# Summing the halves of three weight matrices by adding DMAs in place of VectorE, in a gated graph network kernel

## What was changed

The load of each weight from HBM now brings only the first 256 columns (256 KB in place of 512 KB for w3, w4 and w5). When a first half has landed, GpSimd issues a DMA that reads the second half from HBM and adds it to the first in SBUF. VectorE's sums of w4 and w5, and its two passes for w3 - w4, are replaced by one subtraction of the summed w4 from the summed w3. The bias loads come behind the three adding DMAs on GpSimd. The buffer `w5_sum` (2 KB per partition) is gone, and w4 and w5 are transposed from where they were loaded.

```diff
-        w5_sum = sb("w5_sum", [P, DT, D])
...
-        w_in = {"w3": v_sb, "w4": r_sb, "w5": z_sb,
-                "u3": change[:, 0, :].rearrange("p (t d) -> p t d", t=DT),
-                "u5": change[:, 1, :].rearrange("p (t d) -> p t d", t=DT)}
-        w_sum = {"w4": rh[:, 0, :].rearrange("p (t d) -> p t d", t=DT),
-                 "w3": rh[:, 1, :].rearrange("p (t d) -> p t d", t=DT),
-                 "w5": w5_sum[:, :, :]}
-        w_nat = {**w_sum, "u3": w_in["u3"], "u5": w_in["u5"]}
+        def square(t, half_of):
+            return t[:, half_of, :].rearrange("p (t d) -> p t d", t=DT)
+
+        w_in = {"w3": square(v_sb, 0), "w4": square(r_sb, 0), "w5": square(z_sb, 0),
+                "u3": square(change, 0), "u5": square(change, 1)}
+        w_change = square(rh, 1)
+        w_nat = {**w_in, "w3": w_change}
...
             for w, src in (("u3", u3_w), ("w4", w4_w), ("w3", w3_w), ("w5", w5_w), ("u5", u5_w)):
-                sp.dma_start(w_in[w][:, :, :], src.rearrange("(t p) i -> p t i", p=P)).then_inc(w_loaded[w], 16)
+                sp.dma_start(w_in[w], src.rearrange("(t p) i -> p t i", p=P)[:, :, 0:D]).then_inc(w_loaded[w], 16)
...
-            pool.wait_ge(adj_loaded[1], 16)
+            for w, src in (("w4", w4_w), ("w3", w3_w), ("w5", w5_w)):
+                pool.wait_ge(w_loaded[w], 16)
+                pool.dma_start(w_in[w], src.rearrange("(t p) i -> p t i", p=P)[:, :, D:2 * D],
+                               accum_op=ALU.add).then_inc(w_summed[w], 16)
             for i, src in enumerate((w3_b, w4_b, w5_b, u3_b, u5_b)):
                 pool.dma_start(bias_in[:, i, :], src.rearrange("(t p) -> p t", p=P),
...
-                if w in w_sum:
-                    pe.wait_ge(w_added, 1 + list(w_sum).index(w))
+                if w in ("w4", "w5"):
+                    pe.wait_ge(w_summed[w], 16)
+                elif w == "w3":
+                    pe.wait_ge(w_change_ready, 1)
                 else:
                     pe.wait_ge(w_loaded[w], 16)
...
-            def add_difference():
-
-                dve.wait_ge(w_loaded["w3"], 16)
-                dve.wait_ge(w_added, 1)
-                nc.vector.tensor_tensor(w_sum["w3"], w_in["w3"][:, :, 0:D], w_sum["w4"],
-                                        ALU.subtract).then_inc(w3_part_ready, 1)
-                dve.wait_ge(w3_part_ready, 1)
-                nc.vector.tensor_tensor(w_sum["w3"], w_sum["w3"], w_in["w3"][:, :, D:2 * D],
-                                        ALU.add).then_inc(w_added, 1)
-
-            def add_weight_halves(w):
-
-                dve.wait_ge(w_loaded[w], 16)
-                nc.vector.tensor_tensor(w_sum[w], w_in[w][:, :, 0:D], w_in[w][:, :, D:2 * D],
-                                        ALU.add).then_inc(w_added, 1)
+            def subtract_weights():
+
+                for w in ("w4", "w3"):
+                    dve.wait_ge(w_summed[w], 16)
+                nc.vector.tensor_tensor(w_change, w_in["w3"], w_in["w4"], ALU.subtract).then_inc(w_change_ready, 1)
...
-                if q == NT - 1:
-                    add_weight_halves("w4")
                 prepare_low(q)
...
-            add_difference()
             a_low(0, 0, 0)
-            add_weight_halves("w5")
+            subtract_weights()
             prepare_low(NT)
             a_low(0, 0, 1)
```

More of the change, by code:

```diff
@@ L216, in gated_graph_steps_kernel @@
         a_hi_ready = sem("a_hi_ready")
-        w_added = sem("w_added")
-        w3_part_ready = sem("w3_part_ready")
+        w_summed = {w: sem(f"{w}_summed") for w in ("w4", "w3", "w5")}
+        w_change_ready = sem("w_change_ready")
         first_hT_ready = sem("first_hT_ready")
```

## The computation

```python
h = x
for _ in range(3):
    a_in = einsum('nm,bmd->bnd', in_mat, h)
    a_out = einsum('nm,bmd->bnd', out_mat, h)
    av = concatenate([a_in, a_out], axis=-1)                 # 512 features
    z = sigmoid(lin(av, w3_w, w3_b) + lin(h, u3_w, u3_b))    # w3_w, w4_w, w5_w: (256, 512)
    r = sigmoid(lin(av, w4_w, w4_b) + lin(h, u3_w, u3_b))
    hv = tanh(lin(av, w5_w, w5_b) + lin(r * h, u5_w, u5_b))
    h = (1.0 - z) * h + z * hv
out = layernorm(x + h)
```

## Where the time went without the edit

| | |
|---|---|
| time, median of 3 (lowest to highest) | 936.4 us (936.13 to 936.73) |
| profiled execution: time, span | 935.79 us, 934.0 us |
| PE busy in the span | 926.0 us (99%) |
| DVE busy | 699.5 us (75%) |
| ACT busy | 414.1 us (44%) |
| POOL busy | 21.4 us (2%) |
| chain that ended last | PE 98%, DVE 1% |

### One profiled run, no edit

The page is one execution under the profiler, slowest core; times in us unless marked ns, Lnnn a source line. Parts: engine busy times, 40 slices in busy tenths (PEclk is TensorE's granted clock), DMA queues, the critical chain, the costliest instruction groups (busy, mean ns, idle before and its releaser), DMA issues.

```text
span 934.0 us, 11408 instructions
## 1 busy us (share of the span) xinstructions
PE 926.0 (99%) x4126; PEld 767.8 (82%) x4126; DVE 699.5 (75%) x1183; ACT 414.1 (44%) x700; POOL 21.4 (2%) x30
## 2 busy tenths in 40 slices
PE   9999999999999999999999999999999999999997
PEld 8888888888888888888888888888888888888886
DVE  6767677776777677877778677876778777787686
ACT  5543454444544444444444454344444444445444
POOL 2000000000000000000000000000000000000001
PEclk9999999999999999999999999999999999999999
DMA  6321133222222231223212332224212331223212
GB/s 203 90 68 46 50 80 96 68 67 70 65 90 67 77 80 45 90 67 107 50 45 90 83 97 45 45 91 110 69 45 45 111 114 45 46 51 82 72 23 67
DMA packets 69279, 68.90 MB, mean 74 GB/s; under 512 B 5392, under 2 KB 64784, under 8 KB 69264
## 3 DMA queue, kind: packets, MB, share of 16 engines
q1 hardware_dynamic: 68528, 68.18, 26.5%
q10 hardware_dynamic: 576, 0.52, 0.2%
q0 software_dynamic: 160, 0.01, 0.0%
HBM read 19.40 MB, written 8.39 MB: 30 GB/s over the span
## 4 chain that ended last, share of the span: by engine, by line
PE 98%; DVE 1%; ACT 0%; issue 0%; ACTq 0%; DVEq 0%
PE bank L431 32%; PE bank L430 32%; PE bank L432 32%; PE bank L522 0%; PE bank L516 0%; DVE hT_lo L813 0%; PE bank L486 0%; ACT y L744 0%; DVE adjT_lo L785 0%; PE bank L530 0%; DVE hT L953 0%; DVE stats L958 0%; DVE rh L794 0%; DVE change L947 0%; DVE rh L791 0%
## 5 line engine op out<-in xcount | busy, mean ns | idle before, releaser
L1050 DVE TENSOR_TENSOR rh<-r_sb,hT 128x512 f32<-128x512 f32 x96 | 66.5, 693 | 112.1 <-ACT r_sb L703 111.9
L430 PE MATMUL bank<-adjT_hi,nat_hi 128*128 128x512 f32 x376 | 146.3, 389 | 0.0
L431 PE MATMUL bank<-adjT_lo,nat_hi 128*128 128x512 f32 x376 | 146.3, 389 | 0.0
L432 PE MATMUL bank<-adjT_hi,nat_lo 128*128 128x512 f32 x376 | 146.3, 389 | 0.0
L625 ACT CAST aT_hi<-bank 128x512 fp32r<-128x512 f32 x96 | 56.6, 589 | 197.6 <-PE bank L432 196.0
L703 ACT ACTIVATE r_sb<-bank,bias 128x512 f32<-128x512 f32 x96 | 66.3, 691 | 147.7 <-PE bank L432 147.7
L657 ACT ACTIVATE v_sb<-bank,bias 128x512 f32<-128x512 f32 x94 | 65.0, 692 | 131.5 <-PE bank L432 131.5
L839 DVE TENSOR_TENSOR change<-v_sb,hT 128x512 f32<-128x512 f32 x94 | 65.2, 693 | 64.6 <-ACT v_sb L657 64.6
L860 DVE STREAM_TRANSPOSE h_blocks<-hT 128x512 f32<-128x512 f32 x94 | 101.3, 1078 | 0.0
L430 PEld LDWEIGHTS bank<-adjT_hi,nat_hi 128*128 128x128 f32 x376 | 70.6, 188 | 14.7
L431 PEld LDWEIGHTS bank<-adjT_lo,nat_hi 128*128 128x128 f32 x376 | 70.6, 188 | 14.7
(11 more groups left out here) (111 smaller groups left out, 1735.2 us busy)
## 6 DMA issues: line engine op xcount, KB each, us to landing
nat<-h_blocks SPq DMA_DIRECT2D x186, 128.0 KB, 2.6
x_in<-in_x_dram SPq DMA_DIRECT2D x16, 512.0 KB, 4.0
x_mixed<-in_x_dram SPq DMA_DIRECT2D x15, 512.0 KB, 3.6
hT<-x_blocks SPq DMA_DIRECT2D x60, 128.0 KB, 2.7
out_dram<-y SPq DMA_DIRECT2D x15, 512.0 KB, 4.6
x_res<-x_in SPq DMA_DIRECT2D x14, 512.0 KB, 3.6
adj_in<-in_adj_dram SPq DMA_DIRECT2D x2, 512.0 KB, 5.3
x_mixed<-x_blocks SPq DMA_DIRECT2D x8, 128.0 KB, 2.8
```

The costliest lines, as they stand in the source:

```text
L430: nc.tensor.matmul(out, w_hi, m_hi, start=first, stop=False, skip_group_check=onto)
L431: nc.tensor.matmul(out, w_hi, m_lo, start=False, stop=False, skip_group_check=onto)
L432: return nc.tensor.matmul(out, w_lo, m_hi, start=False, stop=last, skip_group_check=onto)
L1050: nc.vector.tensor_tensor(rh[:, j, :], r_sb[:, j, :], hT[s][:, j, :], ALU.mult).then_inc(rh_ready, 1)
```

## Expected

The prediction took the kernel as bound by TensorE's matmuls. A stream start 2.1 us late plus 0.5 us for the additions made +2.6 us: 939.0 us, between 936.4 and 942.5; faster 0.07, same 0.31, slower 0.62.

## Measured

About level: a run takes 0.25% more time than it did.

The median is 938.67 us (937.61 to 940.75, 15 runs) against 936.38 us (935.73 to 937.38, 15 runs) for the kernel before: ratio 1.0025, 95% interval 1.0019 to 1.0032, so the change costs 2.3 us, a quarter of one percent.

A forecast was written before the change was run, and what follows sets the result against it.

The forecast's parts named there:

- TensorE's chain passes any delay of the start on to the end: First 17 us: whatever the change moves there shifts the TensorE stream behind by the same amount; the later loop is untouched.
- the sums would come at 16.3, 17.1 and 17.9 us: Start: w4, w3, w5 summed then; half of w4 in at 10.4, 0.78 us per issue, 5.9 us landing like a bias load.
- The next step, 17.1 and 0.6 for the subtraction: Start, after w3's sum at 17.1: the subtraction takes 0.6 us, to 17.8, before w3's transposes (0.4).
- the addition itself is worth 0.5 us: Adding DMAs at the start: they move 256 KB each and read their target too, put at 0.5 us more.
- taking the VectorE passes away would be worth a microsecond if the halves came in time: Start: four VectorE passes of about 0.6 us go, one returns; stream about a microsecond earlier if sums came as early.
- the granted clock might fall while TensorE waits: Start, slow side: TensorE nearly idle for some 3 us, its clock might fall, adding a microsecond or two.
- an addition might land in 2.7 us: Strongest opposite case: landing like quiet 128 KB moves, w5 summed by 14.7, stream near 15.9, 935.4 us; faster overall 0.07.
- The sum of +2.6 us: Whole forecast: the stream starting 2.1 us late, at 19.0, plus 0.5 us for the additions.
- The queue term: Start: landings of 5.9 us, as a bias load beside other loads, lead to a stream start at 19.0, 2.1 us late.
- the addition term: Adding DMAs at the start: 0.5 us more for moving 256 KB each and reading their target too.

## Afterwards

### Why the prediction was right, and where its terms were off

The main cause: each matrix now needs two transfers, one after the other, and the second, which adds, is the slow kind. In the change the sums of w4, w3 and w5 land at 16.1, 17.5 and 18.75 us, where VectorE's last sum, with both halves in by 13.7 us, had been done at 16.1. TensorE's steady stream starts at 19.93 us in the profiled execution (19.05 with the clock held at full by dummy matmuls) in place of 16.93, and the end shifts with it: 938.67 us against 936.38 us. The second halves copied in without waiting for the first, with no addition, gave 935.58 us, no loss at all; copied after waiting, 937.5 us; added after waiting, 938.67 us. By these medians the wait and its own landing cost about 1.3 us (936.22 to 937.5) and the addition about 1 us. With the clock held at full, the addition is 1.0 us of the start (19.05 against 18.04) and 0.65 us of the median (938.15 against 937.5).

- That TensorE's chain passes any delay of the start on to the end: right. The last piece of the chain came 3.63 us later in a span that was 3.6 us longer, and from the first product with w4 to the end it is 914.2 us before and after.
- That the sums would come at 16.3, 17.1 and 17.9 us, by taking the 5.9 us that a bias load took beside other loads: the size was nearly right, 5.9, 6.4 and 6.9 us, the reason only in part. (The next step, 17.1 and 0.6 for the subtraction, makes 17.7 us, not 17.8.) The prediction saw mostly a queue behind other loads. With the loads of the second graph moved out of the way w4's addition still took 4.4 us, and w5's 6.4 instead of 6.9. The other loads account for 1.5 us of the first addition and about 0.6 us of when the last one lands.
- That the addition itself is worth 0.5 us: undersized, by the start at least. Copied in place of added, the same bytes let the stream start at 18.04 us, 1.0 us ahead of the additions at full clock (19.05), and the median fell by 0.65 us from the kernel with dummy matmuls and by about 1 us from the change. GpSimd's queue held 44.5% of the sixteen engines from 8 to 20 us with the additions, 22.0% with the copies.
- That taking the VectorE passes away would be worth a microsecond if the halves came in time: VectorE's passes were indeed on the chain before, but the most that any run got was the kernel with no sums of halves at all, whose stream started at 16.48 us, 0.45 us earlier, and whose time is not clear of no change (935.58 against 936.02 us, ratio 0.9983 to 1.0003). From 6.92 to 16.48 us TensorE was busy there without a break, so no earlier sums could have given more.
- That the granted clock might fall while TensorE waits, as a risk of one or two microseconds: it happened in the profiled execution (0.50, the 1.2 GHz level, from 18 to 21 us, after pauses of 1.2 and 1.1 us). Dummy matmuls in those pauses kept it at 1.00, and the first product came 0.9 us earlier, 0.2 us of that because w3's addition landed earlier. The time was still 938.15 us, so the clock is the smaller part of the median: in the profiled execution it cost about 1.5 us, but only four of the fifteen executions had a mean clock of 0.996, below anything before. What makes it fall is not settled by these runs: with w5 alone added, one pause of 2.3 us left it at 1.00. The Trainium skill, page "TensorE: Matmul & The Clock Gate", section "What's actually happening", says that the clock has these two levels and is set by how busy TensorE has lately been; the traces with and without the dummy matmuls agree.
- That an addition might land in 2.7 us, as a small quiet move does, and the time come out at 935.4 us: no run with an addition came near. The fastest addition took 4.4 us. The Trainium skill, page "DMA: Bandwidth & Descriptors", section "Anatomy of one DMA — SWDGE (gpsimd) path", has a DMA from GpSimd at about 2.0 us plus its bytes at 436 GB/s; an estimate from it for 256 KB is 2.6 us, and no run here shows that, for a copy (5.3 us, beside other loads) or an addition.

The sum of +2.6 us stands against a measured 2.3 us. The queue term put the stream's start at 19.0 us without any addition, where the copies started it at 18.04; the addition term was 0.5 us where 1.0 was measured at the start. The two partly cancelled, so that the total came this close is in part luck; the path (w4's first half, the issue, w3's addition, the subtraction, the transposes) was right. w5 summed alone by an adding DMA, which cost 1.3 us with a landing of 4.63 us, shows that one such transfer on the path is enough for half of it.

### What to carry to other kernels

A DMA that adds onto loaded data is a second transfer in series with the first: count from the landing of the first one, then the issue, then a landing. Take work off an engine only if what replaces it is in before that engine would have been done; VectorE's four passes of about 0.7 us each, 2.7 us in all, were shorter than one landing of 4.4 to 6.9 us. On a path that ends in TensorE, look also at what its pauses do to the granted clock behind them.

### What the runs showed of the hardware

- The additions moved at about half the pace of plain transfers. From 14 to 18 us the kernel with the additions had almost nothing else in flight, and moved 0.73 MB at a mean of 183 GB/s with the engines shown as busy nearly throughout:

```profile
DMA packets 827, 0.73 MB, mean 183 GB/s; under 512 B 121, under 2 KB 825, under 8 KB 827
...
q0 software_dynamic: 821, 0.72, 117.8%
```

  The share adds up the times of all packets, and can pass 100%. Plain loads made nearly all of the traffic in the same trace from 10 to 14 us, at 359 GB/s, and most of their packets, too, were under 2 KB:

```profile
DMA packets 1082, 1.44 MB, mean 359 GB/s; under 512 B 57, under 2 KB 956, under 8 KB 1082
```

  So small packets by themselves do not explain a pace of half.

- An adding DMA of 256 KB was recorded as 272 packets and a copy of the same rows as 80: of the additions' packets from 14 to 18 us nearly all were under 2 KB (825 of 827), of the copies' 159 of 367 were between 2 and 8 KB. GpSimd's records of the three issues grew from 0.88, 0.73 and 0.72 us to 1.39, 1.72 and 2.19 us, though the starts stayed 0.7 to 0.9 us apart in both.
- Of the 0.79 MB in GpSimd's queue only 0.06 MB had moved by 14 us, 3.8 us after the first issue, while loads issued earlier by SyncE were still running. The Trainium skill, page "DMA: Bandwidth & Descriptors", section "Issuing engines are not separate DMA queues", says that DMAs of all engines run on the same sixteen and interleave; w4's addition, 5.9 us beside the other loads and 4.4 us without the two of the second graph, agrees.
